# Layer norm folded into ScalarE's tangent, and one clip moved to GpSimd, in a soft mixture of experts

**Profile.** How to read it: one execution, slowest core, us unless ns; L and a number is a source line. 1 busy time by engine, 2 the same in 40 slices (tenths; PEclk the granted TensorE clock), 3 DMA queues, 4 the chain that set the end, 5 groups by cost and what they waited for, 6 DMA issues and landing times. The chain is left out here.

```text
span 4593.2 us, 95010 instructions
## 1 busy us (share of the span) xinstructions
PE 4221.9 (92%) x39150; PEld 1880.7 (41%) x39150; DVE 4025.9 (88%) x5557; ACT 3227.8 (70%) x6013; POOL 860.0 (19%) x966
## 2 busy tenths in 40 slices
PE   7699999999999799979997999999999997999799
PEld 4222222322222466548762222223222225656587
DVE  5799999999988699859948999999999877988699
ACT  3377898889999455535544788987889994555454
POOL 2100000100001477710001000011000012777000
PEclk9699999999999899989997999999999998999899
DMA  7100000000000022273141000000000001223631
GB/s 177 69 15 9 2 16 16 9 16 9 2 2 2 28 101 92 88 266 129 56 119 35 21 3 2 16 16 9 15 9 2 2 2 42 103 89 113 227 147 75
DMA packets 96665, 246.75 MB, mean 54 GB/s; under 512 B 14820, under 2 KB 59188, under 8 KB 87860
## 3 DMA queue, kind: packets, MB, share of 16 engines
q1 hardware_dynamic: 91464, 234.10, 13.9%
q0 software_dynamic: 4768, 6.59, 1.1%
HBM read 140.81 MB, written 98.58 MB: 52 GB/s over the span
## 5 line engine op out<-in xcount | busy, mean ns | idle before, releaser
L860 ACT ACTIVATE b_att_pt<-ps 128x512 f32<-128x512 f32 (+3 forms) x2304 | 1145.4, 561 | 212.1 <-PE ps L792 183.8
L860 ACT ACTIVATE a_att_pt<-ps 128x512 f32<-128x512 f32 (+3 forms) x2304 | 1145.1, 561 | 210.1 <-PE ps L792 181.2
L915 DVE TENSOR_REDUCE b_att_mx<-ps 128x2 f32<-128x1024 f32 (+3 forms) x1040 | 1146.1, 1164 | 87.0 <-PE ps L756 74.6
L915 DVE TENSOR_REDUCE a_att_mx<-ps 128x2 f32<-128x1024 f32 (+3 forms) x1040 | 1145.7, 1163 | 85.6 <-PE ps L756 72.8
L811 PE MATMUL ps<-a_att_pt,a_v 128*17 128x256 f32 (+1 forms) x8704 | 673.7, 382 | 10.6 <-ACT a_att_osb L847 9.7
L811 PE MATMUL ps<-b_att_pt,b_v 128*17 128x256 f32 (+1 forms) x8704 | 672.5, 381 | 10.5 <-ACT b_att_osb L847 9.8
L792 PE MATMUL ps<-a_q,a_k 51*128 51x512 f16 (+3 forms) x1152 | 364.4, 371 | 0.2 <-ACT a_att_pt L860 0.2
L792 PE MATMUL ps<-b_q,b_k 51*128 51x512 f16 (+3 forms) x1152 | 363.7, 370 | 0.5 <-ACT b_att_pt L860 0.4
L756 PE MATMUL ps<-a_k,a_q 48*128 48x512 f16 (+3 forms) x1152 | 298.4, 384 | 47.8 <-DVE a_att_mx L915 38.8
L756 PE MATMUL ps<-b_k,b_q 48*128 48x512 f16 (+3 forms) x1152 | 296.6, 381 | 47.2 <-DVE b_att_mx L915 38.6
L792 PE MATMUL ps<-b_att_q,b_att_k 51*128 51x512 f16 (+3 forms) x1152 | 331.8, 365 | 1.3 <-ACT b_att_pt L860 0.8
(11 more groups left out here) (351 smaller groups left out, 6768.4 us busy)
## 6 DMA issues: line engine op xcount, KB each, us to landing
logits_kept<-f_disp_kept SPq DMA_DIRECT2D x64, 512.0 KB, 2.6
logits_kept<-g_disp_kept SPq DMA_DIRECT2D x64, 512.0 KB, 2.6
f_xtok<-logits_kept SPq DMA_DIRECT2D x10, 2048.0 KB, 7.9
g_xtok<-logits_kept SPq DMA_DIRECT2D x10, 2048.0 KB
f_xlnT<-in_expert_w SPq DMA_DIRECT2D x64, 256.0 KB, 5.2
g_xlnT<-in_expert_w SPq DMA_DIRECT2D x64, 256.0 KB
f_phi<-logits_kept SPq DMA_DIRECT2D x6, 2048.0 KB, 8.3
g_phi<-logits_kept SPq DMA_DIRECT2D x6, 2048.0 KB
```

Source lines behind the costliest of these rows:

```text
L860: act.activation(pt[:, s % PT_RING, i, 0:width], ps[:, at:at + width], ACT.Exp, scale=unscale).then_inc(pt_ready, 1)
L915: dve.tensor_reduce(mx[u % 2][:, h:h + 2, t, c], both, AX.X, ALU.max).then_inc(ring_read, 1)
```

**Starting point.**

| what | value |
|---|---|
| median of three runs | 4586.99 us (4584.14 to 4587.77) |
| profiled execution, own time | 4594.89 us |
| its span, granted TensorE clock | 4593.2 us, 0.965 |
| busy: TensorE, VectorE, ScalarE, GpSimd | 92%, 88%, 70%, 19% |
| TensorE logits of a unit, twelve matmuls (L1157) | 2.75 us |
| TensorE products of a unit, 24 matmuls (L1169) | 2.78 us |
| GpSimd's low part (L1253), mean of one | 2133 ns |
| VectorE over 8 us at 1976 to 1984 and 13 us at 1984 to 1997 | 4.46 and 10.09 us busy |
| DMA engines' busy share at 1976 to 1984, 1997 to 2007 | 0.83, 1.07 |

**Computes.**

```python
def _L0_ffn_ref(x, phi_w, phi_b, expert_w, expert_b):
    ...
    logits = (jnp.einsum('tzd,ed->tze', x, phi_w) + phi_b).reshape(t, z, n, p)
    D = jax.nn.softmax(logits, axis=3)
    C = jax.nn.softmax(logits, axis=2)
    X_tilde = jnp.einsum('tznp,tzd->npd', D, x)
    X_tilde = jnp.clip(X_tilde, -33000.0, 65000.0)
    mu = jnp.mean(X_tilde, axis=-1, keepdims=True)
    var = jnp.mean(jnp.square(X_tilde - mu), axis=-1, keepdims=True)
    X_tilde = (X_tilde - mu) * jax.lax.rsqrt(var + LN_EPS)
    X_tilde = jnp.tanh(X_tilde)
    Y_tilde = jnp.einsum('npd,ndH->npH', X_tilde, expert_w) + expert_b[:, None, :]
    Y = jnp.einsum('tznp,npH->tzH', C, Y_tilde)
    return Y
```

**Change tried.** The first half's clip goes from VectorE to GpSimd, where it stands at the end of GpSimd's unit 37, behind the multiplication of unit 37 and the low part of unit 36. VectorE's normalising of 16 blocks goes; one small instruction makes shift = -mean/deviation, and ScalarE's tangent takes scale and shift as operands, one block at a time. In dispatch there is one such tangent in each of units 45 to 52, where two of four blocks each stood in units 47 and 49. In the experts the inverse is taken ahead of the first sum.

```diff
@@ dispatch, ScalarE
-                if n in (NORM_AT + 10, NORM_AT + 12):
-                    b = 4 * (n > NORM_AT + 10)
-                    act.wait_ge(x_normed, b + 4)
-                    act.activation(xacc[:, b:b + 4, :], xacc[:, b:b + 4, :], ACT.Tanh).then_inc(tanh_done, 1)
+                if NORM_AT + 8 <= n < NORM_AT + 8 + HALF_EB:
+                    b = n - NORM_AT - 8
+                    act.wait_ge(x_normed, 1)
+                    act.activation(xacc[:, b, :], xacc[:, b, :], ACT.Tanh, scale=rs[:, b:b + 1], bias=shift[:, b:b + 1]).then_inc(tanh_done, 1)
@@ dispatch, GpSimd
                 pool.tensor_tensor(d, d, rds[:, n % 2, :].unsqueeze(2).broadcast_to([P, UN, PS]), ALU.mult).then_inc(d_made, 1)
                 if n:
                     low(n - 1)
+                if n == NORM_AT:
+                    y = xacc[:, 0:HALF_EB, :]
+                    pool.wait_ge(xa_kept, HALF_EB // 2)
+                    pool.tensor_scalar(y, y, -33000.0, 65000.0, ALU.max, ALU.min).then_inc(clipped, 1)
@@ dispatch, VectorE
             def norm_step(i):
-                if i == 0:
-                    y = xacc[:, 0:HALF_EB, :]
-                    dve.wait_ge(xa_kept, HALF_EB // 2)
-                    dve.tensor_scalar(y, y, -33000.0, 65000.0, ALU.max, ALU.min).then_inc(clipped, 1)
-                elif i <= 4:
+                if 1 <= i <= 4:
                     dve.wait_ge(clipped, 1)
...
                 elif i == 7:
                     dve.wait_ge(v_sd_done, 1)
                     dve.reciprocal(rs[:, :], sdv[:, :]).then_inc(v_rs_done, 1)
-                elif 8 <= i <= 11:
                     dve.wait_ge(v_rs_done, 1)
-                    for b in (2 * i - 16, 2 * i - 15):
-                        dve.tensor_scalar(xacc[:, b, :], xacc[:, b, :], mv[:, b, 0:1], rs[:, b:b + 1],
-                                          ALU.subtract, ALU.mult).then_inc(x_normed, 1)
+                    dve.scalar_tensor_tensor(shift[:, :], mv[:, :, 0], -1.0, rs[:, :], ALU.mult, ALU.mult).then_inc(x_normed, 1)
@@ experts_and_combine, TensorE
-                wait(pe, tanh_done, bg - 1)
+                wait(pe, tanh_done, 4 * (bg - 1))
@@ experts_and_combine, ScalarE
-                act.wait_ge(x_normed, b + 4 - EB // 2)
-                act.activation(yt[:, b:b + 4, :], yt[:, b:b + 4, :], ACT.Tanh).then_inc(tanh_done, 1)
+                act.wait_ge(x_normed, 1)
+                for i in range(b, b + 4):
+                    act.activation(yt[:, i, :], yt[:, i, :], ACT.Tanh, scale=rs[:, i:i + 1], bias=shift[:, i:i + 1]).then_inc(tanh_done, 1)
@@ experts_and_combine, VectorE
                 dve.wait_ge(rs_done, 1)
-
-            def normalise(bg):
-                for b in range(4 * bg, 4 * bg + 4):
-                    dve.tensor_scalar(yt[:, b, :], yt[:, b, :], mv[:, b, 0:1], rs[:, b:b + 1],
-                                      ALU.subtract, ALU.mult).then_inc(x_normed, 1)
+                dve.scalar_tensor_tensor(shift[:, HALF:EB], mv[:, HALF:EB, 0], -1.0, rs[:, HALF:EB], ALU.mult, ALU.mult).then_inc(x_normed, 1)
...
             take_expert(1)
+            invert()
             add(0, 1)
             take_expert(2)
             add(0, 2)
-            invert()
-            normalise(2)
             take_expert(3)
-            normalise(3)
             add(0, 3)
```

More of the change, by code:

```diff
@@ L1097, in dispatch @@
         stats, mv = sb("stats", [P, HALF_EB, 6]), sb("mv", [P, HALF_EB, 2])
-        ve, sdv, rs = (sb(n, [P, HALF_EB]) for n in ("ve", "sdv", "rs"))
+        ve, sdv, rs, shift = (sb(n, [P, HALF_EB]) for n in ("ve", "sdv", "rs", "shift"))
         NORM_AT = T + LAG + 1
@@ L1349, in experts_and_combine @@
         stats, mv = sb("stats", [P, EB, 6]), sb("mv", [P, EB, 2])
-        ve, sdv, rs = sb("ve", [P, EB]), sb("sdv", [P, EB]), sb("rs", [P, EB])
+        ve, sdv, rs, shift = sb("ve", [P, EB]), sb("sdv", [P, EB]), sb("rs", [P, EB]), sb("shift", [P, EB])
         bias = sb("bias", [NE, D])
```

**Forecast.** With TensorE and VectorE both nearly full, VectorE was taken to set dispatch's pace. Per mixture 6.3 us lateness less 0.6 and 0.3 gained, 2 x (6.3 - 0.6 - 0.3) = 10.8 us more: 4598 us, range 4590 to 4607.

**Outcome.** Run time went up by 0.55%.

The changed kernel takes 4609.91 us in the median of five runs (4606.33 to 4612.03), the kernel before 4585.74 us in five (4576.02 to 4587.77): 24.2 us more. The ratio is 1.0055, with a 95% interval of 1.0041 to 1.0068. The profiled execution has a span of 4608.2 us at a granted clock of 0.967. The range forecast, 4590 to 4607, is missed by 3 us; the direction is as forecast.

The account below looks back on a forecast made before the run.

Parts of the forecast that it names:

- That VectorE would wait for the clip, and that nothing would give the wait back: Dispatch, unit 38: VectorE's first statistics need the clip; next maximum 6.3 us late, not recovered up to unit 43.
- When the clip would begin: GpSimd, unit 37: after the multiplication starting at 1811.59 us and the low part, at 1810.8 + 1.9 + 2.1 us.
- How long the clip would take, scaled from a cast: GpSimd: about 2.2 us for 2048 columns, scaled from a 0.40 us cast of 256, ending at 1817.0 us.
- The lateness, forecast at 6.3 us: VectorE's next maximum after the first statistics starts at 1817.6 us instead of 1811.34, in each mixture.
- What TensorE would do meanwhile: During VectorE's wait: TensorE idles about 4 us, and a lower clock may follow, mostly hidden behind VectorE.
- What VectorE's normalising was worth: Dispatch: first pair of 2.73 us hidden by 5.16 us idle; three others, 0.64 us each, cost at most 1 us together.
- What eight tangents on ScalarE cost: ScalarE's 5.2 us loop: eight tangents at 0.35 us replace two of 1.05, some 0.7 us more.
- a net gain of 0.6 us per mixture: Dispatch: gain counted from the clip's 1.1 us and normalising leaving VectorE, against the added tangent time on ScalarE.
- The experts' part: Experts' stretch: the weights' DMA sets the pace, so at most 0.3 us gained per mixture.
- The other side, that the idle stretch at unit 45 absorbs the wait: Idle of about 5 us at unit 45 absorbs the wait, freed VectorE time counts fully: about 4584 us; within 0.2% had 0.30.

**Why the prediction was wrong: the wait was foreseen, the clip behind it was sized at a third.**

The main cause of the 24.2 us is the clip's place and length on GpSimd. VectorE's first statistics wait for it, and it stands behind two other instructions in GpSimd's queue and takes 7.08 us. VectorE idles 11.97 us in each mixture, and 10.3 us of that reach the end of dispatch (10.5 and 10.0 us in the two mixtures). With the clip alone put back on VectorE the kernel took 4589.4 us against 4583.7 before, 5.8 us more instead of 24.2; with the clip alone moved in the kernel before it took 4607.4 us, 23.7 us more. The rest, under 3 us per mixture, is lost by ScalarE's eight separate tangents, net of what VectorE's normalising cost before.

Point by point:

- **That VectorE would wait for the clip, and that nothing would give the wait back.** Right. VectorE sets the pace from there to unit 43 with a statistics step in nearly every unit, and the lateness was 10.5 and 10.0 us from unit 41 to unit 44. Only 0.7 us came back, at unit 39, where a maximum of 256 columns took 0.42 us instead of 1.15.
- **When the clip would begin**, behind the multiplication and the low part in GpSimd's queue. Right. The forecast was 1814.8 us on the clock of the trace before. The traces are 8.3 us apart at unit 36 (1790.1 and 1781.8), so the measured 1806.54 is 1814.8 there.
- **How long the clip would take, scaled from a cast.** This step failed. The estimate was 2.2 us, taken from a 0.40 us cast of 256 columns as if every one-input instruction on GpSimd ran at that rate. Measured: 7.08 us. The clip of 256 columns took 1.07 us, so per column it needs 3.35 ns, more than the 1.9 to 2.1 ns of the two-input instructions in the same loop (1.91 and 2.13 us for 1024). A clip has two arithmetic steps and a cast none; which part of it is slow wasn't taken apart. The lateness, forecast at 6.3 us, should have been 6.3 + 4.9 - 0.7 = 10.5 us: 4.9 us more for the clip, less the 0.7 that came back.
- **What TensorE would do meanwhile**: idle for about 4 us, then run at a lower clock, mostly hidden behind VectorE. The mechanism was right, the size was not: TensorE idled 9.20 us, as the wait was longer, and its next logits took 4.58 us instead of 2.75. VectorE, still busy with a unit, didn't wait for them.
- **What a page would have said of the clip.** The Trainium skill's page "GPSIMD Engine Reference", in 4.1 "Engine selection", calls one-input elementwise work on GpSimd roughly line-rate. This kernel's clip disagrees: 7.08 us against the 1.16 that the same clip took on VectorE, six times as long. The measurement decides.
- **What VectorE's normalising was worth.** Right, at most 1 us per mixture: it measured 0.87 (units 46 to 53 without any tangent, 37.97 us with normalising and 37.10 without). The pair that took 2.73 us was hidden, as forecast; VectorE idled 7.56 us at that place afterwards instead of 5.16.
- **What eight tangents on ScalarE cost.** The mechanism, ScalarE's loop of 5.2 us as tight as TensorE's, was right; the size was not. A tangent of one block with scale and shift as operands takes 0.60 us, of which 0.50 are spent in the loop (ScalarE's next instruction starts 0.50 us after it), where 0.35 was assumed. Over eight units ScalarE's lag also reaches the turn of unit 53, where TensorE transposes the kept maxima: its idle time grows from 1.91 to 2.89 us, and its next logits take 4.3 to 4.5 us instead of 2.76 (with the clip cut to one block 2.76 and 4.09 us behind the same idle time, so that the slower clock doesn't come each time). With the clip's 1.1 us, normalising and tangents were forecast at a net gain of 0.6 us per mixture; they were 2.8 us lost behind unit 46. The 1.1 us shouldn't have been in that gain: the lateness was already reckoned from rows in which VectorE still did the clip, so they were counted twice.
- **A page that has the tangent's price.** The Trainium skill's page "ScalarE: Activation LUTs", in "What ACT_TABLE_LOAD costs", gives 186 ns + 0.833 ns for each column, and 93 ns more for each operand that is read per partition. By it the tangent takes an estimated 186 + 213 + 186 = 585 ns, and the one of 1024 columns without such operands 1039 ns. The traces agree: 597 and 1052 ns.
- **The experts' part.** At most 0.3 us per mixture was forecast as a gain. None was seen: the stretch took 1.3 and 1.0 us more, within the spread of 84.7 to 87.6 us that the same old code shows. TensorE waits there for the weights' transfers in every kernel that was run, 7.5 to 11.0 us in the first mixture.
- **The other side, that the idle stretch at unit 45 absorbs the wait.** It did not: units 44 to 46 took 18.4 us before and after. In that stretch TensorE waits 4.84 us for ScalarE, which has two table loads of 1.28 us each just before, and this comes later with everything else.

The sum as it should have been, per mixture: 10.3 for the clip, 2.8 for the tangents less the normalising, together some 26 us for both, against 24.2 measured, with an interval of 19 to 31.

**What to carry to other kernels.**

Moving an instruction to an idle engine makes its consumer wait for that engine's queue as well as for the instruction, so look up the time at which the new engine gets to it, and price it by a row of the same operation on that engine, not of a cheaper one; with only a cheap row at hand, the range has to reach up to the dearest per-column rate that the engine shows, or past it. An engine that is 70% busy can still be in a serial loop as long as the bottleneck's: here each tangent cost its 0.5 us although ScalarE waited for GpSimd 2.1 us in every unit. Folding a scale into an activation splits it by blocks, and eight fixed costs may exceed the pass that was saved.

**What the runs showed of the hardware that was not expected.**

- GpSimd's clip (maximum, then minimum with constants, f32) takes 3.35 ns for each column and 0.21 us beside them, from 256 and 2048 columns (1.07 and 7.08 us). That is dearer than its two-input multiplication (1.91 us for 1024). Why is open.
- A small VectorE instruction on 128x256 takes very different times: the maximum over the two halves 0.42 us at 1817.71 in the changed kernel, while GpSimd was idle, and 1.05 to 1.45 us elsewhere; the first normalising pair of before 2.73 us against 0.64 for the others, while a GpSimd instruction ran until 1852.4. That the two engines got in each other's way is read from the overlap only; no run took it apart.
- The length of an idle stretch alone doesn't say at which clock TensorE goes on. Behind one of 2.89 us twelve matmuls took 4.3 to 4.5 us in the changed kernel and with the clip back on VectorE, but 2.76 and 4.09 us with the clip cut to one block; behind 4.84 us they took 4.05 to 5.30 us, and behind 1.9 us 2.76. The granted clock over 1905 to 1910 us after the change was 0.71; over the same logits before (1901.6 to 1907 us of that trace) it was 1.00.
- Stages that no kernel here touched differ by up to 7 us between profiled executions (1596.5 to 1603.9 us up to the first subtraction), while units 6 to 36 of dispatch agree to 0.1 us. Differences of a few us are better read from the stretches than from the totals.
